# Order of transposes, selects and copies around the first FFN units of a fused cross-attention and FFN kernel

## The edit

TensorE: the eight row transposes are grouped in pairs and the second four stand between ffn_pair calls; the transposes and subtractions of weight units 5, 6 and 7 stand later, between the ffn_pair calls of the second token pair; ffn_pair takes its even k blocks first and then the odd ones, with a wait for the row half of each; the weight transposes of units 0 to 3 change places with pieces of stage one. ScalarE: the copies follow the new order, the square root of the second pair stands behind w_high(4), and y_scale(4) ahead of w_high(12). VectorE: two selects stand between the last two x1 additions, and two fewer ahead of the second pair's row statistics. GpSimd: rows 4 to 7 are scaled together, one leaf earlier, and there is one more buffer for leaf 0 (AHEAD 4), which takes its room from a smaller scratch space. No arithmetic is added or left out.

```diff
--- before.py
+++ after.py
@@ -56,19 +56,20 @@
 PAIRS = ((0, 1), (2, 3))
 Q1_BANKS = (2, 3, 4, 5, 2, 5, 3, 5)
 ORDER = ([(0, t) for t in range(NT)] + [(1, t) for t in range(NT)] + [(c, t) for pair in PAIRS for c in (2, 3) for t in pair])
-ROWS_AFTER = {(5, 3): (0, 1), (5, 4): (2, 3), (6, 5): (4, 5), (6, 6): (6, 7)}
+ROWS_AFTER = {(5, 3): (0, 1), (5, 4): (2, 3), (6, 4): (4, 5, 6, 7)}
 Y_BANKS = 2
-AHEAD = 3
+AHEAD = 4
+OUT_ADD_BEFORE = {10: 0, 11: 1, 13: 2, 14: 3}
 PAIRED = 4
 TOP = 1024.0
 TOP_WORD = float(np.array([0x64006400], np.int32).view(np.float32)[0])
 QUAD = 32
 
 
-FILL_AFTER = {8: 8, 12: 9, 15: 10, 18: 11, 22: 12, 24: 13, 26: 14, 28: 15}
-SUBTRACT_AFTER = {half + 1: m for half, m in FILL_AFTER.items() if m != UNITS - 1}
+FILL_AFTER = {9: 8, 12: 9, 15: 10, 18: 11, 22: 12, 24: 13, 26: 14, 28: 15}
+SUBTRACT_AFTER = {8: 7, **{half + 1: m for half, m in FILL_AFTER.items() if m != UNITS - 1}}
 SQUARES = tuple((t, part) for pair in PAIRS for part in range(2) for t in pair)
-X1_AFTER = {5: (6, 7)}
+X1_AFTER = {4: (4, 5), 5: (6, 7)}
 
 X1_OUT_AFTER = {8: (6, 7)}
 EARLY = 12
@@ -396,10 +397,11 @@
             leaves(0)
             zero_points()
             for n in range(1, UNITS):
-                if n - 3 in Y_AFTER:
-                    out_add(Y_AFTER[n - 3])
+                if n in OUT_ADD_BEFORE:
+                    out_add(OUT_ADD_BEFORE[n])
                 leaves(n)
-            out_add(Y_AFTER[LAST - 2])
+            for o in range(len(OUT_ADD_BEFORE), len(Y_AFTER)):
+                out_add(o)
 
         @block.scalar
         def _(act):
@@ -487,13 +489,15 @@
             def unit_step(n):
                 if 2 * PAIRED < n <= EARLY:
                     w_low(n - 1)
+                if n == EARLY:
+                    y_scale(Y_AFTER[n])
                 w_high(n)
                 if n >= EARLY:
                     w_low(n)
                 leaves(n + 2)
                 for o in X1_OUT_AFTER.get(n, ()):
                     x1_copy(o)
-                if n in Y_AFTER:
+                if n in Y_AFTER and n != EARLY:
                     y_scale(Y_AFTER[n])
 
             def y_scale(o):
@@ -543,29 +547,29 @@
             ctx_scale(1, 0)
             ctx_scale(1, 1)
             ctx_scale(1, 2)
+            ctx_scale(1, 3)
             w_high(0)
-            ctx_scale(1, 3)
             w_low(0)
             ctx_scale(2, 0)
             ctx_scale(2, 1)
+            ctx_scale(2, 2)
             w_high(1)
-            ctx_scale(2, 2)
             w_low(1)
             ctx_scale(2, 3)
+            w_high(2)
             ctx_scale(3, 0)
             ctx_scale(3, 1)
+            w_low(2)
+            ctx_scale(3, 2)
+            ctx_scale(3, 3)
             x1_square(0, 0)
-            ctx_scale(3, 2)
             x1_square(1, 0)
-            ctx_scale(3, 3)
-            w_high(2)
             x1_square(0, 1)
             x1_square(1, 1)
-            w_low(2)
+            w_high(3)
             root(4, slice(0, 2))
-            w_high(3)
+            w_low(3)
             x1_square(2, 0)
-            w_low(3)
             x1_square(3, 0)
             n_high(0)
             n_high(1)
@@ -577,31 +581,31 @@
             n_low(3)
             x1_square(2, 1)
             x1_square(3, 1)
+            w_high(4)
             root(5, slice(2, 4))
-            w_high(4)
             w_low(4)
             n_high(4)
+            n_high(5)
+            n_low(4)
+            n_low(5)
+            n_high(6)
+            n_high(7)
+            n_low(6)
+            n_low(7)
+            act.wait_ge(bias_in, 16)
             w_high(5)
             w_low(5)
-            n_low(4)
-            n_high(5)
-            n_high(6)
-            n_low(5)
-            n_low(6)
-            n_high(7)
-            n_low(7)
-            act.wait_ge(bias_in, 16)
+            x1_copy(0)
+            x1_copy(1)
+            leaves(9)
+            y_scale(0)
             w_high(6)
             w_low(6)
-            x1_copy(0)
-            x1_copy(1)
-            y_scale(0)
-            w_high(7)
-            leaves(9)
-            w_low(7)
             x1_copy(2)
             x1_copy(3)
+            w_high(7)
             y_scale(1)
+            w_low(7)
             x1_copy(4)
             x1_copy(5)
             for n in range(2 * PAIRED, LAST - 1):
@@ -831,9 +835,11 @@
             x_stats(2)
             x_stats(3)
             normal_q1(3, slice(2, 4))
-            some(12)
-            x1_chunk(0)
-            some(5)
+            some(13)
+            x1_chunk(0, PAIRS[0])
+            some(1)
+            x1_chunk(0, PAIRS[1])
+            some(4)
             x1_chunk(1, PAIRS[0])
             dve.wait_ge(bias_in, 16)
             step(V.tensor_scalar(ro[:, 1], bia[:, :], col(TF), None, ALU.mult))
@@ -841,16 +847,18 @@
             x1_chunk(1, PAIRS[1])
             some(4)
             x1_chunk(2, PAIRS[0])
-            some(8)
+            some(7)
             x1_chunk(3, PAIRS[0])
             mean_n(PAIRS[0])
             some(1)
             normal_n(4, PAIRS[0], lambda: some(1))
             x1_chunk(2, PAIRS[1])
-            some(6)
-            x1_chunk(3, PAIRS[1])
+            some(5)
+            x1_add(3, 2)
+            some(2)
+            x1_add(3, 3)
             mean_n(PAIRS[1])
-            some(5)
+            some(2)
             normal_n(5, PAIRS[1], lambda: None)
             for _ in selects:
                 pass
@@ -898,7 +906,7 @@
                         pe.wait_ge(r_lo, 1)
                     elif n == PAIRED:
                         pe.wait_ge(n_lo, 4)
-                    elif n == PAIRED + 2:
+                    elif n == PAIRED + 1:
                         pe.wait_ge(n_lo, 8)
                     if n:
 
@@ -920,7 +928,7 @@
                 if n == 1:
                     pe.wait_ge(w_out, 4 * PAIRED)
                 elif n == 5:
-                    pe.wait_ge(w_out, 4 * PAIRED + 8)
+                    pe.wait_ge(w_out, 4 * PAIRED + 4)
                 elif n % ROWS == 0:
 
                     pe.wait_ge(x1_added, nth(2 + n // ROWS, 3))
@@ -988,13 +996,16 @@
 
                 o, h = n // 2, n % 2
                 m = slice(pair[0] * P, (pair[-1] + 1) * P)
-                pe.wait_ge(n_lo, 4 if pair[0] == 0 else 8)
+                rows = 4 if pair[0] == 0 else 8
                 pe.wait_ge(w_out, 4 * n + 4)
-                for k in range(8 * h, 8 * h + 8):
-                    w = wT(o)[:, k]
-                    T.matmul(acc[:, o, m], w[:, 0], nT[:, k, 0, m], start=k == 0, stop=False)
-                    T.matmul(acc[:, o, m], w[:, 0], nT[:, k, 1, m], start=False, stop=False)
-                    last = T.matmul(acc[:, o, m], w[:, 1], nT[:, k, 0, m], start=False, stop=k == KT - 1)
+
+                for u in range(2):
+                    pe.wait_ge(n_lo, rows - 1 + u)
+                    for k in range(8 * h + u, 8 * h + 8, 2):
+                        w = wT(o)[:, k]
+                        T.matmul(acc[:, o, m], w[:, 0], nT[:, k, 0, m], start=k == 0, stop=False)
+                        T.matmul(acc[:, o, m], w[:, 0], nT[:, k, 1, m], start=False, stop=False)
+                        last = T.matmul(acc[:, o, m], w[:, 1], nT[:, k, 0, m], start=False, stop=k == KT - 1)
                 if h == 1 and pair[0]:
                     last.then_inc(f_done, 1)
 
@@ -1052,32 +1063,32 @@
             x1_piece(0, 3, p0)
             x1_piece(0, 3, p1)
             w_fill(0)
-            x1_piece(1, 0, p0)
-            x1_piece(1, 1, p0)
+            for j in range(PIECES):
+                x1_piece(1, j, p0)
             w_subtract(0)
-            x1_piece(1, 2, p0)
-            x1_piece(1, 3, p0)
-            w_fill(1)
             x1_piece(1, 0, p1)
             x1_piece(1, 1, p1)
-            w_subtract(1)
+            w_fill(1)
             x1_piece(1, 2, p1)
             x1_piece(1, 3, p1)
-            for j in range(PIECES):
-                x1_piece(2, j, p0)
+            w_subtract(1)
+            x1_piece(2, 0, p0)
+            x1_piece(2, 1, p0)
+            w_fill(2)
+            x1_piece(2, 2, p0)
+            x1_piece(2, 3, p0)
             x1_piece(3, 0, p0)
+            w_subtract(2)
             x1_piece(3, 1, p0)
-            w_fill(2)
             x1_piece(2, 0, p1)
             x1_piece(2, 1, p1)
+            w_fill(3)
             x1_piece(3, 2, p0)
             x1_piece(3, 3, p0)
-            w_subtract(2)
             x1_piece(2, 2, p1)
             x1_piece(2, 3, p1)
-            w_fill(3)
+            w_subtract(3)
             x1_piece(3, 0, p1)
-            w_subtract(3)
             x1_piece(3, 1, p1)
             n_fill(0)
             x1_piece(3, 2, p1)
@@ -1086,40 +1097,37 @@
             x1_piece(3, 3, p1[:1])
             n_subtract(1)
             n_fill(2)
-            x1_piece(3, 3, p1[1:])
             n_fill(3)
             n_subtract(2)
+            x1_piece(3, 3, p1[1:])
             n_subtract(3)
             ffn_pair(0, p0)
             w_fill(4)
```

(35 more changed lines are left out.)

## What the kernel has to compute

```python
def fake_quant(x, scale, zp):
    q = jnp.clip(jnp.round(x / scale + zp), 0.0, 255.0)
    return (q - zp) * scale

def L0_xattn_ref(x1, x2, ...):          # x1: layernorm(x), x2: ctx (2048 x 2048)
    return jnp.matmul(fake_quant(x1, s1, z1), fake_quant(x2, s2, z2))

def L0_ffn_ref(x, qweight, lut4, lut8, bias):
    e = jnp.linalg.norm(x, axis=-1)
    mask = e > 64.0
    w_l = dequant_kbit(qweight, lut4, 4)   # lut4[o, 4-bit code of (o, i)]
    w_h = dequant_kbit(qweight, lut8, 8)
    y_l, y_h = x @ w_l.T, x @ w_h.T
    return jnp.where(mask[..., None], y_h, y_l) + bias

x = x + tanh(g_xattn) * L0_xattn_ref(layernorm(x), ctx, ...)
x = x + tanh(g_ffn) * L0_ffn_ref(layernorm(x), qweight, lut4, lut8, bias)
```

## Where the time went without the edit

| | us |
|---|---|
| time, median of 3 runs | 231.69 (231.59 to 233.7) |
| span of the profiled execution, slowest core | 230.1 |
| spans of all cores | 226.8 to 230.1 |
| TensorE busy (share of the span) | 195.2 (85%) |
| VectorE busy | 201.6 (88%) |
| GpSimd busy | 162.1 (70%) |
| ScalarE busy | 137.3 (60%) |

### Its profile

One profiled execution on the slowest core, in us unless ns is written; L12 is line 12 of the kernel. 1 busy time (PEld: TensorE's weight loads), 2 busy tenths in 40 slices (PEclk: granted clock), 3 DMA queues, 4 the chain that ended last, 5 costly groups with the idle time before them and its releaser, 6 DMA issues.

```text
span 230.1 us, 3205 instructions; the slowest of 8 cores (226.8 to 230.1 us)
## 1 busy us (share of the span) xinstructions
PE 195.2 (85%) x1122; PEld 112.7 (49%) x1122; DVE 201.6 (88%) x314; ACT 137.3 (60%) x136; POOL 162.1 (70%) x149
## 2 busy tenths in 40 slices
PE   0004979999999999987997599999999999599994
PEld 0003546454444545655894489745554545145441
DVE  3998899689998999969889999999999999797921
ACT  8438696997886935776338558453627422537230
POOL 8593099946766884699599997993979777684000
PEclk9999999999999999997999999999999999799999
DMA  4999989899999200000000101010010100000011
GB/s 70 320 336 328 340 264 286 253 249 306 336 346 290 87 4 0 3 0 3 0 3 0 45 0 48 0 46 4 0 46 0 48 0 0 12 35 29 20 46 46
DMA packets 13507, 24.45 MB, mean 106 GB/s; under 512 B 2736, under 2 KB 3760, under 8 KB 12976
## 3 DMA queue, kind: packets, MB, share of 16 engines
q1 hardware_dynamic: 13488, 24.19, 33.4%
HBM read 22.09 MB, written 2.10 MB: 105 GB/s over the span
## 4 chain that ended last, share of the span: by engine, by line
PE 39%; DVE 28%; POOL 13%; issue 11%; DMA 3%; ACT 3%; SPq 1%; DVEq 0%; POOLq 0%; ACTq 0%
PE acc L983 23%; DVE leaf L729 18%; POOL leaf L343 11%; DVE st L764 4%; DMA xs<-x 3%; PE acc L1015 3%; PE acc L1017 3%; PE acc L1016 3%; PE tp L907 3%; DVE mk L708 2%; POOL q_area L377 2%; PE tp L914 1%; PE acc L981 1%; ACT leaf L423 1%; ACT area L465 1%
## 5 line engine op out<-in xcount | busy, mean ns | idle before, releaser
L343 POOL TENSOR_SCALAR leaf<-b,lutd,lut 128x1024 f32<-128x1024 uint8 x113 | 133.9, 1195 | 27.9 <-DVE leaf L729 24.7
L729 DVE COPY_PREDICATED leaf<-mk,leaf 128x1024 f32<-128x1024 uint8 (+2 forms) x120 | 143.2, 1236 | 5.7 <-ACT leaf L423 2.8
L983 PE MATMUL acc<-area,q_area 128*128 128x512 f16 x256 | 61.9, 387 | 0.6 <-ACT area L465 0.5
L983 PEld LDWEIGHTS acc<-area,q_area 128*128 128x128 f16 x256 | 25.2, 99 | 29.9 <-issue 1.7
L465 ACT ACTIVATE area<-area,par,der 128x2048 uint8<-128x2048 f32 x16 | 33.2, 2090 | 3.5 <-DMA area<-ctx 3.5
L481 ACT ACTIVATE area<-tp 128x1024 f16<-128x1024 f32 (+2 forms) x10 | 8.5, 853 | 34.0 <-PE tp L907 34.0
L1015 PE MATMUL acc<-area 128*128 128x512 f16 x64 | 25.0, 390 | 2.7 <-ACT q_area L503 2.7
L1016 PE MATMUL acc<-area 128*128 128x512 f16 x64 | 24.8, 387 | 0.0
L1017 PE MATMUL acc<-area 128*128 128x512 f16 x64 | 24.8, 387 | 0.0
L423 ACT ACTIVATE leaf<-b,lut,lutd 128x1024 f32<-128x1024 uint8 x15 | 17.8, 1231 | 2.8 <-DVE b L695 2.8
L995 PE MATMUL acc<-area,wT_lower 128*128 128x256 f16 x64 | 18.2, 285 | 1.2 <-ACT area L515 1.2
(11 more groups left out here) (119 smaller groups left out, 255.6 us busy)
## 6 DMA issues: line engine op xcount, KB each, us to landing
area<-ctx SPq DMA_DIRECT2D x16, 1024.0 KB, 10.4
xs<-x SPq DMA_DIRECT2D x4, 1024.0 KB, 13.1
out<-q_area SPq DMA_DIRECT2D x8, 256.0 KB, 2.2
qw<-planes SPq DMA_DIRECT2D x4, 256.0 KB, 6.1
lut<-lut SPq DMA_DIRECT2D x1, 64.0 KB, 3.7
par<-par SPq DMA_DIRECT2D x1, 3.0 KB, 3.0
bia<-bias SPq DMA_DIRECT2D x1, 4.0 KB, 14.5
```

What stands on the lines that cost most here:

```text
L343: G.tensor_scalar(leaf[:, i] if i else first_leaf(n), b0_bytes(n), lutd[:, n // 2, i:i + 1], lut[:, n // 2, 2 * i:2 * i + 1], ALU.mult, AL ...
L729: V.copy_predicated(L[dst][:, part], mk_bytes[:, bit - 1, part], L[src][:, part]).then_inc(selected, 1)
L983: last = T.matmul(bank(c, t), q1T[:, t, k], q2[:, c % 2, k], start=k == 0, stop=k == KT - 1)
```

## Measured

The changed kernel took 244.08 us (median of 5 runs, 243.18 to 257.36). The kernel before got two more runs, of 247.62 and 266.05 us, and with them has a median of 233.7 us. In all five executions of the changed kernel most cores, in four of them every core, show a mean granted clock of 0.924 or less, so a low clock stands inside this ratio.

A forecast was written before the change was run, and what follows sets the result against it. VectorE's selects were taken to bind the end; caps of 2.7 us (TensorE) and 2.8 us (VectorE's waits) sum to 5.5 us, of which 4.3 were expected, giving 227.4 us, range 224.0 to 231.0.

The forecast's parts named there:

- the clock only as 1 us to be won: Behind TensorE's later wait for y_scale (line 503): about 1 us of low clock may go together with that 2.7 us wait.
- The transposes in pairs: TensorE, 98 to 132 us: row transposes paired between FFN matmuls, with other moves, bring it through about 4 us earlier.
- ScalarE's copies follow the new order and cost nothing: ScalarE's reordered copies: the prediction named no wait from the earlier leaves(9) and counted no cost for it.
- The wait of 2.7 us for y_scale goes: TensorE's later wait at line 503 goes, y_scale being issued ahead of the weight copies; 2.7 us come back from TensorE alone.
- Another 2.8 us come from VectorE's waits for ScalarE's leaves: VectorE's own chain shortens by the 2.8 us it waited for ScalarE's leaves, if TensorE's transposes run ahead.
- the bound: End of the kernel: VectorE's selects bind, the last ending at 219.4 us, with TensorE about 2.7 us behind them.
- VectorE stalls at the last square root in place of the x1 addition: Between x1 additions: selects fill VectorE's 1.78 us wait, but it stalls at the last square root instead; counted as nothing.
- the rival: Last square root 3 to 4 us late, delaying VectorE and GpSimd: 232.5 us; chance of slower by over 1% 0.06.

## Afterwards

### Why the prediction was wrong

It forecast 227.4 us (224.0 to 231.0), faster; measured were 244.08 us. Two causes lie on each other, and the prediction had neither. It counted the clock only as 1 us to be won and put a lasting loss of it at nothing; and it put at nothing the wait that the early leaves(9) brings. The measured 244.08 us come from the first.

**The 12 us are the clock.** In the first session TensorE's granted clock went to 0.81 at about 152 us on six of eight cores of the profiled execution. On the slowest core its busy time rose by 12.4 us (195.2 to 207.6 us) for the same 1122 matmuls, and the span was 241.8 us; core 0 of the same execution, with the same stop but the clock at 1.00, had a span of 230.5 us. In two later sessions the same kernel, with nothing changed, took 232.7 and 232.2 us, with ratios of 1.0037 (0.9997 to 1.0076) and 1.0014 (0.9995 to 1.0032). In its profiles there the clock is 1.00 from 152 us on, TensorE is busy for 194.7 and 195.6 us, and the spans are 230.1 and 230.2 us. So most of the 5% is no property that the order has in every session.

What brought the 0.81 in the first session is open. In the later sessions neither the dense stretch alone brought it (the change with the unit 9 leaves put back), nor a stop alone (4.8 us and up to 8.7 us of it, put into the kernel before), nor both together (7.2 us in the changed kernel, and the changed kernel itself twice). But on two of the four later chips the changed kernel had no 0.81 either, and on the other two it was not run, so they do not say what in the order mattered in the first session. It may have been the chip or the hour, and it may be that on the first chip this order brings it and the one before does not: no other order was run there, and the profile of the kernel before showed no lasting 0.81. Its two added runs, of 247.62 and 266.05 us, speak for a bad session, but weakly, for their clocks are not on record, and executions like the second are found in three of the four later sessions too (264.55, 266.12 and 267.94 us, with cores at mean clocks down to 0.82). None of its 47 later executions was like the first.

The Trainium skill, page "TensorE: Matmul & The Clock Gate", Part 1, tells of a peak-current limiter that takes a whole die to 13/16 of the clock once three of its cores run dense matmuls. The value agrees: 13/16 is 0.8125, and the profile shows 0.81. Two things do not: cores 0 and 1 kept 1.00 from 165 to 197 us, with TensorE busy all the time, while cores 2 and 3 of the same die were at 0.81; and in the later profiles every core kept 1.00 from 165 to 197 us, with TensorE busy for 30.8 to 32.0 of these 32 us. Here the measurements decide: dense work on all cores is not enough.

**What the order itself did: a gain and a stop of equal size.** Point by point:

- *The transposes in pairs bring TensorE through the stretch from 98 to 132 us about 4 us earlier.* The mechanism was right. TensorE was busy for 31.7 of these 34 us instead of 27.9. But this was worth nothing that could be measured at the end: with the unit 9 leaves put back the whole change gives a ratio of 0.9925 (0.9893 to 0.9957), and y_scale(4) moved alone gives 0.9904 (0.9876 to 0.9931).
- *ScalarE's copies follow the new order and cost nothing.* This is the step in the order that failed; the prediction put it at nothing without naming it. The diff puts leaves(9) ahead of y_scale(0) and w_high(6). It waits until unit 8's second select has read the buffer, 5.0 us; w_high(6), whose input was long there, stands behind it, and TensorE stops for 4.3 us. The clock dipped to 0.5 (1.2 GHz) behind it. With leaves(9) moved back behind w_high(7), or only behind w_high(6), the kernel took 0.9925 and 0.9899 of before in place of 1.0014 to 1.0037: the place of that one call is worth about 1%, some 2.5 us. In the first of the later profiles of the changed kernel ScalarE's leaves for unit 14 then come 2.6 us later than before (198.60 against 195.98 us), and so do unit 14's selects (201.05 against 198.43 us); both spans are 230.1 us. VectorE still waits 2.2 us for ScalarE's leaves there (2.8 us before).
- *The wait of 2.7 us for y_scale goes, with the low clock behind it, of which the selects let 2.7 us through.* Right. With y_scale(4) moved alone the span of the slowest core fell from 230.1 to 227.4 us and the time by 2.2 us.
- *Another 2.8 us come from VectorE's waits for ScalarE's leaves.* Wrong. With y_scale moved alone the wait ahead of unit 14's selects stayed (1.39 us against 1.49); the one ahead of unit 15's (1.33 us) went, but TensorE waits for none of the selects behind it. Where the first was gone, with the change and the unit 9 leaves put back, these selects began no earlier (198.38 us), as VectorE came to them 1.4 us later; what made it later is open. On cores whose clock never dipped the selects were within 1 us of the bound already: before, TensorE took up unit 14 some 0.8 us after their end (206.04 and 206.85 us), and with y_scale alone it waits 1.73 us for them. Start of unit 15's mask, which follows them, on such a core, before, with y_scale alone, and with the change and the leaves put back:

```profile
206.07 0.96 DVE L708 TENSOR_TENSOR mk<-qw,mk 128x768 int32<-128x768 int32 x1
```

```profile
205.92 0.96 DVE L710 TENSOR_TENSOR mk<-qw,mk 128x768 int32<-128x768 int32 x1
```

```profile
206.32 0.96 DVE L712 TENSOR_TENSOR mk<-qw,mk 128x768 int32<-128x768 int32 x1
```

  The spans of these cores are 226.8, 226.0 and 226.4 us. From there on some 20 us of transposes and matmuls follow on TensorE. The gains of 2 us come from the cores where a dip had put TensorE behind the selects (230.1 us before, 227.4 us after), and the slowest core is the metric.
- *VectorE stalls at the last square root in place of the x1 addition, the rival being that the root comes 3 to 4 us late.* Neither. The root ran at 110.21 us, against 110.30 before, and VectorE waited 0.34 us both times; its wait ahead of the last addition fell from 1.78 to 0.78 us. The clock on this core was 1.00 from 98 to 132 us, against 0.95, and the unit 4 copy ahead of the root came at 109.20 us, in time.

```profile
110.21 0.20 ACT L412 ACTIVATE ln<-ln 128x2 f32<-128x2 f32 x1
```

```profile
105.06 0.75 DVE L795 SCALAR_TENSOR_TENSOR xs<-acc,der,xs 128x512 f32<-128x512 f32 x1 [0.78 <-PE acc L991]
```

So the main cause of the measured 244.08 us is the clock of 0.81 in that session, worth some 12 us, and why it came is open; without it the change is worth nothing (1.0014 and 1.0037), as the stop of 4.3 us behind the early leaves takes back the 2.2 us of y_scale.

### What to carry to other kernels

Where an engine runs in fixed order, look in a reordering for the one call whose wait is set by another engine's later work: everything behind it inherits that wait, and here moving one call for two leaves behind the next two calls was worth 1%. Before a denser TensorE is priced, find the last point at which it waits for another engine on a core whose clock never dips; what lies behind that point is the least time, and gains ahead of it are worth only what the dipping cores lag. When a ratio comes with another granted clock than the kernel had before, run the same kernel again in another session before explaining it, and each variant beside the kernel that it is to explain.

### What the runs showed of the hardware

A granted clock of 0.81 held from about 152 us to the end on six of eight cores in the one profile of the first session; the mean clocks of 0.915 to 0.924 in three more of its five executions are like those of these six cores. In two other sessions of ten executions each it was there on both dies in none. Two cores of one die were at 0.81 while the other two stayed at 1.00 (165 to 197 us, TensorE busy throughout on all four).

Stops of TensorE of 4.3 to 8.7 us brought dips to 0.5 (1.2 GHz). They were over by about 148 us where TensorE had restarted near 142 us, and by about 153 us where it had restarted near 147 us. Stops of 3.1 us on five cores brought none, and stops of 2.5 us brought one on four cores of eight.

In the kernel before, moving leaves(9) forward cost more than a stop: 3.0% or some 7 us with stops of 3.1 to 4.8 us, and 4.3% or some 10 us with stops of 5.6 to 8.7 us. The low clock follows the stop, and GpSimd waited for y_scale(0) for up to 5.2 and 11.2 us and VectorE for GpSimd's leaves for up to 1.9 and 6.5 us.
